# GNN kernel on one core: the dot product of the edge features moves from the first stage into the backward pass

## What was changed

The features are no longer read in stage one: the fourth number of each record is set to zero and the records are stored as soon as they are made. In the backward pass two pieces of 25 edges per partition are loaded, multiplied and reduced in each of the first 33 laps (66 pieces in all, between the groups), and the dotted features are stored to a plain array, `plain`. Two laps later GpSimd gathers four sets of rows of 512 values from it, two laps after that TensorE transposes them in 16 blocks, and VectorE copies them into the attention slots. The sums of the backward pass use three PSUM banks in place of six, its loop is laid out by laps as in the forward pass, and SyncE loads the attention slots between the feature pieces. In the first lap of the forward pass the projection blocks begin at the seventh group. The branch for inputs whose edges are not in order, which these inputs do not take, gets a loop of its own for the features.

```diff
-    EDGE_STEPS = max(2, SCATTER_STEPS // 5)
-    CHUNK = EC // (2 * EDGE_STEPS)
+    PIECE = 25
+    PIECES = EC // PIECE
...
+    plain = nc.dram_tensor("plain", (E + SIZE, 1), F32)
...
-            dotting = ExitStack()
-            feat = sb("feat", [EDGE_ROWS, 2, CHUNK, ED], F32, dotting)
-            dotting.close()
...
+                sp.dma_start(plain.ap()[E:E + SIZE, :].rearrange("(p u) w -> p (u w)", p=1), zeros[0:1, 0:SIZE])\
+                    .then_inc(blank_stored, 16)
...
-                sp.wait_ge(early_done, 1)
-                load_features(0, 0)
-                load_features(0, 1)
-                with sp.Fori(1, EDGE_STEPS) as step:
-                    for half in range(2):
-                        sp.wait_ge(feat_used, step * 2 + (half - 1))
-                        load_features(step, half)
-
-                sp.wait_ge(features_dotted, 1)
...
                 with sp.If_ne(moved, 0):
+                    sp.dma_start(feat[:, :, :], feat_rows[:, 0:PIECE, :]).then_inc(feat_landed, 16)
+                    with sp.Fori(1, PIECES) as step:
+                        sp.wait_ge(dotted, step * 7)
+                        sp.dma_start(feat[:, :, :], feat_rows[:, bass.ds(step * PIECE, PIECE), :]).then_inc(feat_landed, 16)
...
-                pool.wait_ge(features_dotted, 1)
...
+                        v.up(dve.tensor_scalar(keep_f[:, :], ps_count[:, 2 * NT:2 * NT + 1], nil[:, 0:1], None, ALU.is_equal))
...
+                v.up(dve.tensor_scalar(at_a[:, :], all_start[:, 0:GC], float(E), None, ALU.min))
+                v.up(dve.tensor_copy(keep_i[:, :], keep_f[:, :]))
...
+                v.up(dve.memset(rec_f[:, :, 3], 0.0))
                 settle()
                 dve.sem_inc(recs_made, 1)
-                dve.sem_inc(early_done, 1)
-
-                n = v.n
-                with dve.Fori(0, EDGE_STEPS) as step:
-                    for half in range(2):
-
-                        dve.wait_ge(feat_landed[half], step * 16 + 16)
-                        dve.tensor_tensor(feat[:, half, :, :], feat[:, half, :, :],
-                                          a_edge[:, :].unsqueeze(1).to_broadcast([EDGE_ROWS, CHUNK, ED]),
-                                          ALU.mult).then_inc(vdone, 1)
-                        dve.wait_ge(vdone, step * 2 + (n + half + 1))
-                        dve.tensor_reduce(rec_f[:, bass.ds(step * 2 * CHUNK + half * CHUNK, CHUNK), 3],
-                                          feat[:, half, :, :], AX.X, ALU.add).then_inc(feat_used, 1)
-                v.n += 2 * EDGE_STEPS
-                dve.wait_ge(feat_used, 2 * EDGE_STEPS)
-                dve.sem_inc(features_dotted, 1)
-
                 dve.wait_ge(rows_landed, 16 * GC_M)
...
+                def block_at(m, first=False):
+
+                    if first and m < 12:
+                        return m - 6 if m >= 6 else None
                     return m // 2 if m % 2 and m < 4 * BLOCKS else None
...
-                ps_sum = psum("ps_sum_b", [P, RING, 512], behind)
+                ps_sum = psum("ps_sum_b", [P, SUM_BANKS, 512], behind)
+                ps_turn = psum("ps_turn", [P, GC, 512], behind)
+                feat_all = sb("feat_b", [P, 2, PIECE, ED], scope=behind)
+                feat = feat_all[0:EDGE_ROWS, :, :, :]
+                feature = sb("feature", [EDGE_ROWS, EC], scope=behind)
+                rows_a = feat_all[:, :, :, :].rearrange("p h c f -> p (h c f)")[:, 0:GC * SIZE].rearrange("p (c n) -> p c n", c=GC)
+                a_edge = sb("a_edge_b", [EDGE_ROWS, ED], scope=behind)
...
+                FEAT_LAPS = PIECES // 2
...
+                def laps(eng, one_lap, rest):
+
+                    one_lap(0)
+                    with eng.Fori(1, FEAT_LAPS) as lap:
+                        one_lap(lap)
+                    for lap in range(FEAT_LAPS, FEAT_LAPS + 5):
+                        one_lap(lap)
+                    with eng.Fori(FEAT_LAPS + 5, LAPS) as lap:
+                        one_lap(lap, True)
+                    rest()
...
+                    def load_piece(step, half):
+                        sp.dma_start(feat[:, half, :, :], feat_rows[:, bass.ds(step * 2 * PIECE + half * PIECE, PIECE), :])\
+                            .then_inc(feat_loaded[half], 16)
+
+                    load_piece(0, 0)
+                    load_piece(0, 1)
...
+                    with sp.Fori(1, FEAT_LAPS) as step:
+                        for half in range(2):
+                            sp.wait_ge(reduced, step * 2 + (half - 1))
+                            load_piece(step, half)
+                        for k in range(2):
+                            load_turn(step * 2 + (k - 2))
+                    for turn in range(2 * FEAT_LAPS - 2, TURNS):
+                        load_turn(turn)
+                    sp.wait_ge(reduced, PIECES)
+                    sp.dma_start(plain.ap()[0:E, :].rearrange("(p c) w -> p (c w)", c=EC), feature[:, :]).then_inc(plain_stored, 16)
...
+                    def one_lap(lap, late=False):
+                        for m in range(STRIP):
+                            gather(lap * LAP + m // RING, m % RING)
+                            if isinstance(lap, int) and lap == FEAT_LAPS + 2 and m < GC:
+                                if m == 0:
+                                    pool.wait_ge(plain_stored, 16)
                                 pool.indirect_dma_start(
-                                    gathered[:, q, u, 0:D], None, rows_of_b,
-                                    bass.IndirectOffsetOnAxis(ap=index[:, q, u:u + 1], axis=0)).then_inc(landed[q], 16)
+                                    rows_a[:, m, :], None, plain.ap(),
+                                    bass.IndirectOffsetOnAxis(ap=at_a[:, m:m + 1], axis=0)).then_inc(a_rows_landed, 16)
...
+                    def dot(lap, half, part):
+                        if part == 0:
+                            dve.wait_ge(feat_loaded[half], lap * 16 + 16)
+                            dve.tensor_tensor(feat[:, half, :, :], feat[:, half, :, :],
+                                              a_edge[:, :].unsqueeze(1).to_broadcast([EDGE_ROWS, PIECE, ED]), ALU.mult).then_inc(multiplied, 1)
+                        else:
+                            dve.wait_ge(multiplied, lap * 2 + (half + 1))
+                            dve.tensor_reduce(feature[:, bass.ds(lap * 2 * PIECE + half * PIECE, PIECE)], feat[:, half, :, :],
+                                              AX.X, ALU.add).then_inc(reduced, 1)
+
+                    def one_lap(lap, late=False):
+                        fixed = isinstance(lap, int)
+                        for m in range(STRIP):
+                            match_group(lap * LAP + m // RING, m % RING)
+                            if m % RING:
+                                add(lap * LAP + m // RING, m % RING - 1)
+                            elif m or not fixed or lap:
+                                add(lap * LAP + (m // RING - 1), RING - 1)
+                            if m in (4, 6, 13, 15) and not late and (not fixed or lap < FEAT_LAPS):
+                                dot(lap, m // 9, m in (6, 15))
+                            if fixed and lap == FEAT_LAPS + 4 and m in (12, 13, 14, 15):
+                                u = m - 12
+                                if u == 0:
+                                    dve.wait_ge(a_rows_turned, 1)
+                                    dve.wait_ge(groups_landed, 16 * GROUPS)
+                                for c in range(GC):
+                                    there = slots_sb_a[:, :, 3].rearrange("p (g c u) -> p g c u", c=GC, u=GROUP)[:, :, c, u]
+                                    dve.copy_predicated(there, keep_i[:, :].to_broadcast([P, GROUPS // GC]),
+                                                        ps_turn[:, c, u * P:u * P + GROUPS // GC])
...
+                        if q >= SUM_BANKS:
+                            pe.wait_ge(added[q - SUM_BANKS], turn + (turn0 + 2))
+                        else:
+                            pe.wait_ge(added[q - SUM_BANKS + RING], turn + (turn0 + 1))
+                        for u in range(GROUP_M):
+                            last = nc.tensor.matmul(ps_sum[:, q % SUM_BANKS, 0:COUNT + 1], match[:, q, u, :],
+                                                    gathered[:, q, u, 0:COUNT + 1],
+                                                    start=(u == 0), stop=(u == GROUP_M - 1))
...
+                    def one_lap(lap, late=False):
+                        for m in range(STRIP):
+                            sum_group(lap * LAP + m // RING, m % RING)
+                            if isinstance(lap, int) and lap == FEAT_LAPS + 4 and m == 4:
+                                pe.wait_ge(a_rows_landed, 16 * GC)
+                                for c in range(GC):
+                                    for u in range(GROUP):
```

(128 more changed lines are left out.)

11 lines of the change are left out of this document (3 added, 8 removed).

## The program it belongs to

```python
# layer 0, relational: n = 6250, 16 relations, 256 -> 256
proj = einsum('ni,rio->rno', feat, W)            # once with Wf, once with Wb
m_f = segment_sum((proj_f[etypes, src] + bias) / deg(dst), dst)
m_b = segment_sum((proj_b[etypes, dst] + bias) / deg(src), src)
x = layernorm(x + 2 * (feat @ loop_weight) + self_bias + m_f + m_b)
# layer 1, attention, z = x @ W.T
logits = z[src] @ a_src + z[dst] @ a_dst + e_feat @ a_e     # e_feat: 206250 x 64, float32
e = leaky_relu(logits, 0.2)
alpha = exp(e - max_over_dst(e)) / sum_over_dst(exp(...))
x = layernorm(x + segment_sum(alpha[:, None] * z[src], dst))
```

## Where the time went without the edit

| | |
|---|---|
| time, median of 3 executions | 8434.29 us (8424.73 to 8440.28) |
| the profiled execution: its time, its span | 8465.49 us, 8463.8 us |
| busy share of the span | PE 68%, PEld 42%, DVE 51%, ACT 29%, POOL 63% |
| data moved | 1014.98 MB, 120 GB/s over the span |
| mean granted TensorE clock | 0.832 of full speed |

### Profiler output for the unedited kernel

How to read it: one execution, slowest core, us unless ns; L and a number is a source line. 1 busy time by engine, 2 the same in 40 slices (tenths; PEclk the granted TensorE clock), 3 DMA queues, 4 the chain that set the end, 5 groups by cost and what they waited for, 6 DMA issues and landing times. The chain is left out here.

```text
span 8463.8 us, 108954 instructions
## 1 busy us (share of the span) xinstructions
PE 5725.3 (68%) x19498; PEld 3596.6 (42%) x19498; DVE 4347.4 (51%) x12399; ACT 2420.4 (29%) x7310; POOL 5292.6 (63%) x5430
## 2 busy tenths in 40 slices
PE   7985267777777777666666766666566666666663
PEld 3432034444444444344444444434455455545542
DVE  8864455555543333333333333337566666666666
ACT  2321011111111111100000000012566666666663
POOL 0000067777777777577777777742777777777772
PEclk9987689999999999766666666657899999999996
DMA  4444434444444545544333333352333333333344
GB/s 158 153 174 187 163 128 136 139 136 136 139 145 152 157 152 146 112 111 111 106 105 105 105 104 105 105 85 71 95 102 102 101 101 101 102 101 103 100 99 64
DMA packets 409674, 1014.98 MB, mean 120 GB/s; under 512 B 160692, under 2 KB 207796, under 8 KB 381673
## 3 DMA queue, kind: packets, MB, share of 16 engines
q0 software_dynamic: 259936, 710.20, 32.0%
q1 hardware_dynamic: 113284, 186.77, 6.1%
q10 hardware_dynamic: 36416, 117.59, 3.8%
HBM read 789.92 MB, written 224.25 MB: 120 GB/s over the span
## 5 line engine op out<-in xcount | busy, mean ns | idle before, releaser
L1631 POOL DMA_INDIRECT gathered_z<-z_table,index x1824 | 1821.0, 998 | 593.0 <-issue 487.6
L1018 POOL DMA_INDIRECT gathered_f<-table_f,index x1716 | 1709.4, 996 | 568.7 <-issue 476.7
L1315 POOL DMA_INDIRECT gathered_b<-table_b,index x1716 | 1628.0, 949 | 573.8 <-issue 473.1
L1364 PE MATMUL ps_sum_b<-gathered_b,match_b 128*128 128x257 f32 x3432 | 1473.2, 581 | 711.4 <-DMA gathered_b<-table_b,index 496.3
L1364 PEld LDWEIGHTS ps_sum_b<-gathered_b,match_b 128*128 128x128 f32 x3432 | 885.4, 281 | 1299.4 <-DMA gathered_b<-table_b,index 843.7
L1200 PE MATMUL ps_sum_f<-gathered_f,match_f 128*128 128x257 f32 x3432 | 992.0, 419 | 596.0 <-DMA gathered_f<-table_f,index 562.8
L1769 PE MATMUL ps_o<-gathered_z,probT 128*128 128x258 f32 x3648 | 1070.3, 445 | 377.1 <-ACT probT L1671 377.1
L1345 DVE TENSOR_TENSOR acc_b<-acc_b,ps_sum_b 128x257 f32 x858 | 363.9, 424 | 1397.6 <-PE ps_sum_b L1364 1395.8
L1200 PEld LDWEIGHTS ps_sum_f<-gathered_f,match_f 128*128 128x128 f32 x3432 | 640.3, 201 | 1002.4 <-DMA gathered_f<-table_f,index 616.4
L1769 PEld LDWEIGHTS ps_o<-gathered_z,probT 128*128 128x128 f32 x3648 | 750.3, 216 | 590.3 <-issue 323.1
L1078 DVE TENSOR_TENSOR acc_f<-acc_f,ps_sum_f 128x257 f32 x858 | 363.7, 424 | 1239.3 <-PE ps_sum_f L1200 1216.4
(11 more groups left out here) (255 smaller groups left out, 6268.6 us busy)
## 6 DMA issues: line engine op xcount, KB each, us to landing
table_f<-acc_b ACTq DMA_DIRECT2D x98, 1024.0 KB, 4.3
table_b<-acc_b SPq DMA_DIRECT2D x98, 1024.0 KB, 4.4
feat<-in_edge_attr_dram SPq DMA_DIRECT2D x22, 2343.8 KB
gathered_z<-z_table,index POOLq DMA_INDIRECT x1824
gathered_f<-table_f,index POOLq DMA_INDIRECT x1716
gathered_b<-table_b,index POOLq DMA_INDIRECT x1716
slots_sb_a<-sorted_f SPq DMA_DIRECT2D x456, 8.0 KB
z_table<-z_row SPq DMA_DIRECT2D x49, 129.0 KB, 2.5
```

The lines of the kernel that those rows point to most:

```text
L1018: pool.indirect_dma_start(gathered[:, q, u, 0:D], None, rows_of_f, bass.IndirectOffsetOnAxis(ap=index[:, q, u:u + 1], axis=0)).then_inc(la ...
L1315: pool.indirect_dma_start(gathered[:, q, u, 0:D], None, rows_of_b, bass.IndirectOffsetOnAxis(ap=index[:, q, u:u + 1], axis=0)).then_inc(la ...
L1364: last = nc.tensor.matmul(ps_sum[:, q, 0:COUNT + 1], match[:, q, u, :], gathered[:, q, u, 0:COUNT + 1], start=(u == 0), stop=(u == GROUP_M ...
L1631: pool.indirect_dma_start(gathered[:, q, u, 0:DENOM + 1], None, z_table.ap(), bass.IndirectOffsetOnAxis(ap=index[:, q, u:u + 1], axis=0)). ...
```

## Timing with the edit

Faster: a run takes 3.1% less time than it did.

The changed kernel takes 8166.95 us (median of 3, 8163.51 to 8174.64) against 8434.29 us before: a ratio of 0.9687, 95% interval [0.9668, 0.9706]. The profiled execution spans 8165.3 us.

A forecast was written before the change was run, and what follows sets the result against it. The prediction took feature loads, then dotting, to bound stage one, and GpSimd's gather issue the backward pass. 320 us removed less 55 us added gives 265 us, so 8434 becomes 8170 us, between 8120 and 8245.

The forecast's parts named there:

- 320 us removed from stage one: Stage one: without the features, the first forward gather is issued near 780 us instead of 1099, removing about 320 us.
- 55 us added: Backward pass: 45 us likely for multiplications delaying GpSimd, plus about 10 us for four gathers, a memset and transposes.
- The features hold the projection and the records: Stage one from 540 us: features make table stores wait, TensorE is busy 225 of 403 us; dotting holds the records back.
- TensorE goes on at 0.427 us a matmul, so the projection ends near 730 us: Stage one after 540 us: without features, the 446 matmuls left take 190 us, records being long stored by the end.
- ScalarE needs 22 us or more to issue the second weights: End of stage one: issuing this load still comes before the first gather; like loads took 22 us and 58 us.
- small stores: End of stage one: ScalarE issues these after the second weights, before the first forward gather near 780 us.
- The multiplications delay GpSimd, 45 us within 25 to 113: Backward pass: VectorE operations on two SBUF operands hold up GpSimd's gathers; 25 to 113 us, 45 us likely.
- Four gathers, a memset and the transposes cost about 10 us: Backward pass: these additions for the dotted features were charged about 10 us together.
- The fear of three banks and a ring that no longer covers a gather: Backward pass: delayed sums outrun the ring of six, 0.45 us more per group, 386 us, about 8,500 us; slower: 0.04.
- The attention stays as it is: Attention pass: no change in its time was forecast, nor in the forward pass.

## Review

### Why the prediction came close, and which of its steps were off

The prediction was 8170 us, as 320 us removed from stage one less 55 us added; 8166.95 us were measured. The places of the gain and of the loss were right, but five terms of the sum were mis-sized, and that it came within 3 us is in part luck: with 328 us removed and 75 us added the sum gives 8181 us. The other 14 us lie in stretches that the prediction left unchanged, the forward pass (5 us shorter in the profiled executions) and the attention.

**Main cause.** The kernel is 267 us faster because the first forward gather comes 328 us earlier (771.0 instead of 1099.3 us), and 75 us of that are given back in the backward pass. Most of the gain is the feature loads, not VectorE's dotting: with all dots kept in stage one and 20 of the 22 loads left out, the first gather came at 868.5 us, 231 us of the 328. The remaining 97 us are VectorE's dotting and the storing and reading back of the records behind it (64 us from the last dot to the first gather, before as well as in that kernel), which now run beside the projection or in the backward pass.

**"The features hold the projection and the records": right, and the loads did it by their form.** A load of 125 partitions moved 2.4 MB in 22 us, and kept that pace after the projection had ended. Beside these loads a 1 MB store of the table took 27.3 us to land (median from 600 to 900 us), and 4.2 us before they began. When each was issued as 112 and 13 partitions, with the same bytes and dots, the old kernel fell from 8417 to 8226 us, a ratio of 0.977 against the 0.969 of the whole change; the DMA share rose from 0.47 to 1.00, the traffic from 188 to 319 GB/s, and a table store landed in 12.7 us. Where a transfer of 125 partitions ran alone, the store of the records from 1036 to 1060 us, the DMA share was 0.31 at 131 GB/s. By the Trainium skill (DMA: Bandwidth & Descriptors, Why a DMA increments its semaphore by 16 and not by 1) a copy uses the largest number of DMA engines, up to 16, that divides the outer dimension of both its sides: 5 for 125 rows, 16 for 112. By that rule, the trace agrees: 5 of 16 is 0.3125, beside the 0.31 measured, and the queue that carries the feature loads never had more than five packets under way between 600 and 900 us. That the table's stores were late because part of each waited on the same five engines is argued from this and was not read from a trace.

**"TensorE goes on at 0.427 us a matmul, so the projection ends near 730 us": off by 18 us.** It ended at 748. The records' store now falls into the projection, it has 125 partitions too, and ScalarE waited 24 us for table stores beside it. The 208 us from 540 us on are 196 us of matmuls, 6 more than forecast, with the clock at 0.72 in the 20 us from 560 us, in which TensorE was busy for half the time, and 12 us in which TensorE stood idle. With that store issued as two the projection ended near 739 us and the first gather came 9.4 us earlier.

**"ScalarE needs 22 us or more to issue the second weights": off the other way.** It took 5.3 us, where the like pair took 22 us at the start and 58 us amid the features. I had taken 22 us as the price of an undisturbed issue. In the old kernel the pair took 4.8 us with 20 of the 22 feature loads left out, and 19.3 us with each load issued as 112 and 13 partitions. Behind this pair the prediction left some 28 us of small stores, and they took 16.5 us. The projection ended 18 us late, and the two later terms were 17 and 11 us too dear, which leaves the first gather at 771 instead of 780 us, 328 instead of 320 us removed.

**"The multiplications delay GpSimd, 45 us within 25 to 113": mechanism right, size low.** They cost 70.1 us, 1.06 us for each of the 66, which last 1.82 us; the likely case of 45 us was a guess between its bounds. This stretch of the changed kernel's timeline shows a multiplication and a reduction of the same length beside the gathers:

```profile
4006.59 0.95 POOL L1366 DMA_INDIRECT gathered_b<-table_b,index  x1 [0.30 <-issue]
4007.00 1.82 DVE L1418 TENSOR_TENSOR feat_b<-feat_b,a_edge_b 125x1600 f32<-125x1600 f32 x1
4007.84 1.79 POOL L1366 DMA_INDIRECT gathered_b<-table_b,index  x1 [0.30 <-issue]
...
4011.70 1.82 DVE L1422 TENSOR_REDUCE feature<-feat_b 125x1600 f32 x1
4012.44 0.95 POOL L1366 DMA_INDIRECT gathered_b<-table_b,index  x1 [0.30 <-issue]
```

The gather under way when the multiplication starts is not touched. The next one, issued at 4007.84, takes 1.79 us instead of 0.95: its extra 0.84 us nearly fill the 0.98 us that the multiplication still has to run. The reduction leaves its gathers at 0.95 us. With the multiplications left out and loads and reductions kept, a gather cost 948 ns on average; with the reductions left out, 989 ns, against 990 with both. The multiplication also writes far more to SBUF than the reduction does, but writing alone costs a gather nothing: a memset of 10.7 us in the kernel before runs beside eight gathers at the head of the forward pass, all of 0.94 or 0.95 us. The first of them:

```profile
1100.67 10.68 DVE L1055 MEMSET acc_f<- 128x12740 f32 x1 [2.60 <-issue]
1101.84 0.95 POOL L1018 DMA_INDIRECT gathered_f<-table_f,index  x1 [0.30 <-issue]
```

The Trainium skill (SBUF — State Buffer, Who interferes with whom) says that a VectorE instruction with two SBUF inputs contends with a GpSimd instruction that reads SBUF. By that rule, the trace agrees, at 1.06 us per multiplication: a gather reads its row numbers from `index`, which lies in SBUF. What inside the gather waits was not taken apart.

**"Four gathers, a memset and the transposes cost about 10 us": they cost nothing that shows.** With all of them in place and the feature work of the backward pass left out, that pass and the node stage took 2467.6 us, against 2468.8 before the change. The fear of three banks and a ring that no longer covers a gather (8,500 us) was empty too: the idle time between gathers is 572.9 us against 573.8.

**"The attention stays as it is": true of the code, not of the two traces.** It took 39.8 us less in the profiled execution after, with gathers of 972 ns against 998. In the six kernels of the experiments, whose attention code is the same, it took between 2480 and 2514 us and a gather 972 to 991 ns, so most of a difference of this size can come between single executions of the same attention code, and none of it is credited to the change. The time of the profiled execution before, 31 us above its median, fits. Why it varies was not found out.

### What to carry to other kernels

Before moving a load off the path, look at its own rate: one that keeps about 110 GB/s while stores beside it wait and the DMA share stands at 0.47 may have a bad shape. A transfer of the same 125 partitions alone showed a share of 0.31, and issuing the loads as 112 and 13 partitions gave back 194 us of stage one at no cost that shows. Where the pass that receives the work is paced by GpSimd's DMA issue, price a multiplication of two SBUF operands on VectorE at more than half its length (here 1.06 of 1.82 us), and a reduction of the same length at nothing; other operations were not tried here. Compare traces by the first instruction of each stage, and distrust a difference in a stage whose code is unchanged.

### What the runs showed of the hardware that I had not expected

- A transfer of 125 partitions alone kept 0.31 of the DMA engines busy, and it slows its neighbours: beside the features the table's stores of 1 MB came about every 14 us (28 in 403 us) instead of every 6.9, although the DMA engines were less than half busy on average.
- Issuing the same pair of weight loads took ScalarE's queue 22 us at the start of the kernel, 58 us beside feature loads of 125 partitions, 19 us beside the same loads issued as two, and 5 us with no feature loads in flight. What sets it was not taken apart.
- Of two VectorE operations of 1.8 us on the same float32 tile, the multiplication lengthened the gathers issued beside it by 59 ns on average over the stretch, and the reduction not at all (948 ns).
